# Heavy attention of a routed feed-forward block: paired queries, column tiles, null query on GpSimd, early gathers

### Which function is being tuned?

```python
x = x + 0.5 * L0_ffn(ln(x))
x = x + L0_attn(ln(x))
x = x + 0.5 * L0_ffn(ln(x))
x = x + 0.5 * L1_ffn(ln(x))          # run R1
x = x + L1_attn(ln(x))               # latent attention, run A
x = x + 0.5 * L1_ffn(ln(x))          # run R2

def L1_ffn(x):                        # H = 8 heads, DH = 64, NQ = 64, NKV = 128
    light = local_attn(ln(x), Wqkv, Wout_l)
    sq, iq = route(x, rt_q, NQ)       # 50 iterations, then top_k
    skv, ikv = route(x, rt_kv, NKV)
    xq, xkv = rms(x[br, iq]), rms(x[br, ikv])
    q = xq @ Wq.T
    k, v = split(xkv @ Wkv.T)
    v = v * skv                       # weight of each picked key token
    k, v = concat(null_k, k), concat(null_v, v)
    heavy = (softmax(q @ k.T * DH ** -0.5) @ v) @ Wout_h.T * sq
    out = broadcast(null_q, (b, n, d))
    out = out.at[br, iq].set(heavy)   # tokens that were not picked get null_q
    return out + light
```

### What was edited?

The heavy part is rearranged. The query projection runs once for two batches, with 128 columns instead of 64. The output projection writes its two halves as column tiles on 128 partitions and the put-back, now with 128 rows, adds them; it stands behind the values of the next batch. The weights of the picked keys are split into three bf16 parts, gathered as three columns by bf16 matmuls and summed on VectorE. The null query is no longer a row of the put-back: GpSimd multiplies it with a mask of the tokens that were not picked and adds it to x. The slots are turned at the end of the last light batch, and the first two gathers run inside the end of the light part. The put-back comes one batch later than before, and the order of the steps on each engine changes with it.

```diff
             def turn_slots():
 
-                pe.wait_ge(S["slots"], 3 * S["nth"] + 2)
+                pe.wait_ge(S["slots"], 3 * S["nth"] + 3)
                 for n, rows in enumerate((r_slot, r_w)):
                     for h in range(HALVES):
-                        ins = pe.transpose(bank[3][:, (2 * n + h) * ROUTES:(2 * n + h + 1) * ROUTES],
+                        ins = pe.transpose(bank[1][:, (2 * n + h) * ROUTES:(2 * n + h + 1) * ROUTES],
                                            rows[:, h * P:(h + 1) * P], c("ident", ROUTES)[:, 0:ROUTES])
...
+            def gather(b, parity):
+
+                pe.wait_ge(S["hot"], b + 1)
+                if b > S["first"] + 1:
+                    pe.wait_ge(S["w"], b)
+                    gather_weights(b, parity, bank[3][:, NKV + NQ:NKV + NQ + 3])
+                for h in range(HALVES):
+                    ins = pe.matmul(gathered_bank(S, b)[:, 0:NKV + NQ], y_all[:, (b - first) * HALVES + h, :],
+                                    h_hot[parity][:, h, :], start=h == 0, stop=h == 1)
+                ins.then_inc(S["x_psum"], 1)
+
+            def gather_weights(b, parity, to):
+
+                pe.wait_ge(S["hmark"], b + 1)
+                if b == S["first"]:
+                    pe.wait_ge(S["horder"], S["nth"] * (2 * B + 5) + 5)
+                wait(pe, S["hout"], b - 3)
+                for h in range(HALVES):
+                    ins = pe.matmul(to, h_mark[parity][:, h, :], h_parts[:, h, b - first, 0:3],
+                                    start=h == 0, stop=h == 1, skip_group_check=True)
+                ins.then_inc(S["w_psum"], 1)
+
+            def spread_slots(b):
+
+                wait(pe, S["x_done"], min(b, end - 2))
+                if b > first_of_all:
+                    pe.wait_ge(S["hback"], b)
+                pe.matmul(bank[4][:, 0:T], h_one[:, b - first:b - first + 1].to_broadcast([P, P]),
+                          h_slot[:], start=True, stop=True).then_inc(S["b_psum"], 1)
...
+            def heavy_q(b):
+
+                pe.wait_ge(S["xT"], b + 2)
+                pe.wait_ge(S["w"], b + 2)
+                for t in range(PAIRS):
+                    at = W_AT["h_q"][0] + t * P
+                    ins = pe.matmul(bank[3][:, t * 2 * NQ:(t + 1) * 2 * NQ].rearrange("p (n q) -> p n q", n=2),
+                                    w_sb[:, at:at + P], h_xT[:, :, NKV:NKV + NQ], start=True, stop=True)
+                ins.then_inc(S["q_psum"], 1)
+
...
@@ -2060,7 +2131,8 @@
                     turn_group(3)
                     route_scores()
                 if b == B:
-                    turn_slots()
+                    gather(S["first"], 0)
+                    gather(S["first"] + 1, 1)
                 if behind:
                     project_out(b - 1, 0)
                 if ahead:
@@ -2085,58 +2157,23 @@
                     turn_tops(b + 1, 0)
                 if behind:
                     project_out(b - 1, 1)
+                if b == B - 1:
+                    turn_slots()
                 if ahead2:
                     project_qk("q01", b + 2)
...
-            def gather(b, parity):
-
-                pe.wait_ge(S["hot"], b + 1)
-                for h in range(HALVES):
-                    ins = pe.matmul(bank[1][:, 0:NKV + NQ], y_all[:, (b - first) * HALVES + h, :], h_hot[parity][:, h, :],
-                                    start=h == 0, stop=h == 1)
-                ins.then_inc(S["x_psum"], 1)
-                for h in range(HALVES):
-                    ins = pe.matmul(bank[3][:, 0:1], h_hot[parity][:, h, 0:NKV], h_w[:, h, b - first:b - first + 1],
-                                    start=h == 0, stop=h == 1)
-                ins.then_inc(S["w_psum"], 1)
...
-            def project_q(b):
-                pe.wait_ge(S["w"], b + 1)
-                for t in range(PAIRS):
-                    at = W_AT["h_q"][0] + t * P
-                    ins = pe.matmul(bank[3][:, t * NQ:(t + 1) * NQ], w_sb[:, at:at + P], h_xT[:, NKV:NKV + NQ],
-                                    start=True, stop=True)
-                ins.then_inc(S["q_psum"], 1)
...
             def heavy_project_out(b):
+
                 pe.wait_ge(S["hoT"], b + 1)
+                pe.wait_ge(S["w"], min(b + 4, end))
+                if (b - first) % 2 == 0 and b + 2 < end:
+                    pe.wait_ge(S["kq"], keys_and_queries(b + 2))
                 for j in range(2):
                     for cc in range(2):
                         at = W_AT["h_o"][0] + (2 * j + cc) * D
-                        ins = pe.matmul(bank[7][0:NQ, 0:D], h_oT[:, j, cc * NQ:(cc + 1) * NQ], w_sb[:, at:at + D],
-                                        start=j + cc == 0, stop=j + cc == 2)
+                        rows = slice(cc * NQ, (cc + 1) * NQ)
+                        ins = pe.matmul(bank[3][rows, 0:D], h_oT[:, j, rows], w_sb[:, at:at + D],
+                                        start=j == 0, stop=j == 1, skip_group_check=True, tile_position=(0, cc * NQ))
                 ins.then_inc(S["hout_psum"], 1)
...
-            pe.wait_ge(S["cols"], S["nth"] + 1)
-            gather(first, 0)
-            project_k(first)
-            project_q(first)
+            heavy_k(S["first"], 0)
+            gather_weights(S["first"], 0, bank[2][:, 0:3])
+            gather_weights(S["first"] + 1, 1, bank[2][:, 3:6])
+            heavy_q(S["first"])
             pe.wait_ge(S["light"], S["last"])
             pe.wait_ge(S["zero"], FILLS * (S["nth"] + 1))
             pe.wait_ge(S["slots"], 3 * S["nth"] + 3)
-            project_v(first)
+            heavy_v(S["first"], 0)
 
             if ahead_of:
                 constants, latent_turn, latent_qk, latent_v = latent_prepare_tensor(pe, ahead_of)
@@ -2205,29 +2249,40 @@
 
                 n = b - S["first"] - 3
                 early = ahead_of and 0 <= n < EARLY
-                heavy_scores(b)
+                ahead2, behind2 = b + 2 < end, b - 2 >= S["first"]
+                heavy_scores(b, parity)
+                if last:
+                    heavy_turn_out(b - 1)
+                    put_back(b - 2, parity, b - 2)
+                    heavy_turn(b, 0)
+                    spread_slots(b - 1)
+                    heavy_project_out(b - 1)
+                    heavy_turn(b, 1)
+                    spread_slots(b)
+                    heavy_values(b)
+                    put_back(b - 1, 1 - parity, b)
+                    return
+                if behind2:
+                    put_back(b - 2, parity, b - 2)
+                heavy_k(b + 1, 1 - parity)
                 if early:
                     latent_turn(n)
+                if ahead2:
+                    gather(b + 2, parity)
+                heavy_turn(b, 0)
+                heavy_turn(b, 1)
+                if not first:
+                    spread_slots(b - 1)
+                if early:
+                    latent_qk(n)
+                if parity:
+                    heavy_q(b + 1)
+                heavy_v(b + 1, 1 - parity)
                 if not first:
                     heavy_turn_out(b - 1)
-                if not last:
-                    gather(b + 1, 1 - parity)
-                spread_slots(b)
+                heavy_values(b)
                 if not first:
                     heavy_project_out(b - 1)
-                heavy_turn(b, 0)
-                if not last:
-                    project_k(b + 1)
-                heavy_turn(b, 1)
-                if early:
-                    latent_qk(n)
-                if not last:
-                    project_q(b + 1)
-                if not first:
-                    put_back(b - 1, 1 - parity)
-                heavy_values(b)
-                if not last:
-                    project_v(b + 1)
                 if early:
                     latent_v(n)
                 if ahead_of and n in (-2, -1):
...
+            def mark(b, parity):
+
+                pool.wait_ge(S["hot"], b + 1)
+                if b - S["first"] >= 2:
+                    pool.wait_ge(S["w_psum"], b - 1)
+                at = b - S["first"]
+                pool.tensor_tensor(h_mark[parity][:], h_hot[parity][:, :, 0:NKV],
+                                   h_in3[:, at * HALVES:(at + 1) * HALVES].unsqueeze(2).to_broadcast([P, HALVES, NKV]),
+                                   ALU.mult).then_inc(S["hmark"], 1)
+
+            def lift(b):
+
+                at = b - S["first"]
+                xs = x[:, at * HALVES:(at + 1) * HALVES, :]
+                wait(pool, S["lifted"], 2 * b)
+                pool.tensor_tensor(h_lift[:], w("null_q").unsqueeze(1).to_broadcast([P, HALVES, D]),
+                                   h_unpicked[:, :, at:at + 1].to_broadcast([P, HALVES, D]), ALU.mult)\
+                    .then_inc(S["lifted"], 1)
+                pool.wait_ge(S["lifted"], 2 * b + 1)
+                pool.tensor_tensor(xs, xs, h_lift[:], ALU.add).then_inc(S["lifted"], 1)
+
+            mark(first, 0)
...
             def null_values(b, parity, first, last):
 
```

(193 more changed lines are left out.)

75 lines of the change are left out of this document (36 added, 39 removed).

### What did one profiled run look like?

The page is one execution under the profiler, slowest core; times in us unless marked ns, Lnnn a source line. Parts: engine busy times, 40 slices in busy tenths (PEclk is TensorE's granted clock), DMA queues, the critical chain, the costliest instruction groups (busy, mean ns, idle before and its releaser), DMA issues.

```text
span 828.7 us, 22195 instructions
## 1 busy us (share of the span) xinstructions
PE 775.5 (94%) x8758; PEld 539.9 (65%) x8758; DVE 574.7 (69%) x1616; ACT 402.6 (49%) x1004; POOL 179.7 (22%) x376
## 2 busy tenths in 40 slices
PE   4879999998989999998999799999999999998997
PEld 3845555555856777777787455555466777777885
DVE  4557787875674777676666778878775777776663
ACT  2535445451624454443454267777744454443443
POOL 6003553332010000000237145651200000000000
PEclk9999999997999999999999699999999999999998
DMA  6000000000000000000005303332000000000000
GB/s 237 1 0 1 2 2 1 2 1 1 0 2 2 2 2 3 3 2 2 2 11 136 85 21 99 97 101 76 3 2 2 4 2 2 2 2 2 15 14 26
DMA packets 13764, 20.07 MB, mean 24 GB/s; under 512 B 1504, under 2 KB 12128, under 8 KB 12256
## 3 DMA queue, kind: packets, MB, share of 16 engines
q1 hardware_dynamic: 13520, 18.48, 7.6%
q10 hardware_dynamic: 144, 0.20, 0.1%
HBM read 14.35 MB, written 4.19 MB: 22 GB/s over the span
## 4 chain that ended last, share of the span: by engine, by line
PE 84%; DVE 8%; ACT 5%; issue 2%; DMA 1%; SPq 0%; DVEq 0%; ACTq 0%
PE bank L1945 7%; PE bank L1865 7%; PE bank L1931 5%; PE bank L1185 4%; PE bank L1228 4%; PE bank L1908 4%; PE bank L1872 4%; PE bank L1971 4%; PE bank L1213 3%; PE bank L650 3%; PE bank L2177 2%; PE bank L337 2%; PE bank L662 2%; PE bank L2116 2%; PE bank L2129 2%
## 5 line engine op out<-in xcount | busy, mean ns | idle before, releaser
L1597 DVE TENSOR_REDUCE arena<-bank 128x2 f32<-128x512 f32 x128 | 86.1, 689 | 21.9 <-PE bank L1185 20.0
L1369 ACT ACTIVATE arena<-bank 128x512 f32<-128x512 f32 x128 | 75.6, 599 | 35.3 <-PE bank L1213 34.7
L2555 DVE TENSOR_REDUCE arena<-bank 128x4 f32<-128x768 f32 x64 | 61.2, 957 | 29.0 <-PE bank L1908 25.1
L2300 ACT ACTIVATE arena<-bank 128x768 f32<-128x768 f32 x64 | 51.9, 812 | 29.4 <-PE bank L1937 29.4
L2472 POOL TENSOR_TENSOR arena<-arena,c_sb 128x8 bf16<-128x8 f32 x32 | 7.3, 228 | 270.4 <-issue 234.6
L1865 PE MATMUL bank<-arena,w_sb 128*128 128x256 f32 x256 | 62.6, 384 | 0.7 <-ACT arena L2257 0.7
L1931 PEld LDWEIGHTS bank<-arena 64*64 64x64 f32 x1024 | 35.1, 132 | 32.2 <-issue 30.7
L1931 PE MATMUL bank<-arena 64*64 64x192 f32 (+1 forms) x1024 | 54.8, 309 | 0.7 <-ACT arena L2300 0.7
L1185 PE MATMUL bank<-arena 72*128 72x256 bf16 x256 | 52.2, 289 | 3.2 <-DVE arena L1597 3.0
L2263 ACT ACTIVATE arena<-bank 128x512 f32<-128x512 f32 x32 | 19.1, 598 | 72.2 <-PE bank L1865 72.2
L1865 PEld LDWEIGHTS bank<-arena,w_sb 128*128 128x128 f32 x256 | 45.5, 190 | 8.7 <-issue 2.5
(11 more groups left out here) (318 smaller groups left out, 1795.1 us busy)
## 6 DMA issues: line engine op xcount, KB each, us to landing
arena<-q_dram SPq DMA_DIRECT2D x24, 192.0 KB
arena<-k_dram SPq DMA_DIRECT2D x24, 192.0 KB
w_sb<-w_dram SPq DMA_DIRECT2D x2, 1538.5 KB, 10.7
q_dram<-arena SPq DMA_DIRECT2D x24, 64.0 KB, 2.8
k_dram<-arena SPq DMA_DIRECT2D x24, 64.0 KB, 2.1
x<-x_dram SPq DMA_DIRECT2D x4, 256.0 KB, 4.5
out_dram<-x SPq DMA_DIRECT2D x4, 256.0 KB, 2.3
arena<-arena SPq DMA_DIRECT2D x32, 4.0 KB
```

The lines of the kernel that those rows point to most:

```text
L1369: act.activation(a_pT[:, u % (2 * GROUP), :, :].rearrange("p k t -> p (k t)"), bank[2 + u % 2][:, :], ACT.Exp).then_inc(S["p"], 1)
L1597: dve.tensor_reduce(a_mx[:, i % 2, :, u % GROUP], bank[s % 2][:, :].rearrange("p (h k) -> p h k", h=HALVES), AX_X, ALU.max, negate=True).t ...
L2555: dve.tensor_reduce(S["light_memory"].mx[:, s, :, :, i].rearrange("p h j -> p j h"), two_banks(0)[:, :, 0:SPAN].rearrange("p j (h k) -> p ...
```

### What were the times without the change?

| | before |
|---|---|
| median of 3 executions | 829.09 us (826.36 to 829.78) |
| the profiled execution's own time | 830.87 us |
| its span | 828.7 us |
| PE busy | 775.5 us (94%) |
| PE weight loads (PEld) busy | 539.9 us (65%) |
| DVE busy | 574.7 us (69%) |
| ACT busy | 402.6 us (49%) |
| POOL busy | 179.7 us (22%) |
| chain that ended last | PE 84%, DVE 8%, ACT 5%, issue 2%, DMA 1% |

### Faster or slower?

The kernel now needs 1.3% less time.

| | before | changed |
|---|---|---|
| median | 829.43 us (826.36 to 831.65, 4 runs) | 818.8 us (817.03 to 819.83, 4 runs) |
| ratio, 95% interval | | 0.9872 (0.9836 to 0.9908) |
| the profiled execution, own time and span | 830.87 us, 828.7 us | 817.03 us, 815.2 us |

The two profiled spans lie 13.5 us apart, the medians 10.6 us; the profiled execution of the changed kernel is the fastest of its four.

The account below looks back on a forecast made before the run. The prediction took TensorE's own work to bound the heavy attention: 1.05 us a batch saved less 0.4 of waiting, 9 us over about 14 batches, plus 2.5 us in the openings, 11.5 us in all, giving 817.5 us (811 to 825).

Parts of the forecast that it names:

- TensorE sets the pace: Heavy attention of the second feed-forward run: TensorE is busy for all of 23.10 us in three batches, 7.70 us a batch.
- Paired queries save 0.40 us a batch: Query projection: one run for two batches costs about 0.45 us a batch instead of 0.84, saving 0.40.
- Column tiles take 0.55 us instead of 1.02: Output projection: four matmuls in a row take 1.02 us; as column tiles an estimated 0.55 us, saving 0.45.
- bf16 weights save 0.20 us: Weights' gather, 0.34 us: becomes two bf16 matmuls of three columns, an estimated 0.15 us, saving 0.20 a batch.
- 0.4 us a batch of new waiting, where the second turn of the probabilities needs all four exponentials: Turns of the probabilities: they now follow each other directly, the second needing four exponentials of 378 ns; 0.4 us waiting.
- 9 us over 14 batches: Heavy attention of both runs: net 0.65 us a batch over about 14 full batches gives 9 us.
- 2.5 us for the openings: Opening of each run: loses the gather and its copy, about 1.3 us with the shorter slot chain, so 2.5 us.
- The other side, a chain through the exponentials and GpSimd at over 7.7 us a batch: Heavy batches: maxima, exponentials and GpSimd's new work become the limit, delaying the latent stage; 832 us; slower given 0.05.

### Why was the prediction right?

The change made the kernel faster, 829.43 to 818.8 us (ratio 0.9872, 0.9836 to 0.9908), mainly because the heavy attention's pace is TensorE's own work, and the change took work from it. The forecast was 817.5 us. The last run shows the cause most cleanly, at full clock: its stretch from first to last scores shrank from 52.8 to 46.4 us, and with the query projection in runs of 64 columns again and the output projection in a row again, everything else of the change left in, it took 51.1 us. These two savings are 4.7 of the 6.4 us. The whole of that kernel took 833.23 us, 0.3% more than before the change; there the first run's stretch was 4.2 us longer than before the change, with a fallen clock (0.92 in the mean).

- **TensorE sets the pace.** Right. In the last run's stretch from first to last scores its work fell from 52.8 to 42.3 us, and the stretch from 52.8 to 46.4 us.
- **Paired queries save 0.40 us a batch.** Right. With the pairs undone, a call for two batches took 1.97 us instead of 1.13, which is 0.42 us a batch. The forecast price, 0.89 us a call like a key projection, was met by the one call that followed other matmuls without a wait; the others, behind a wait, took 1.13 us, and that difference belongs to the new waiting. Undone alone, this brought the kernel to 826.36 us (0.9962 against 0.9872, 7.5 us).
- **Column tiles take 0.55 us instead of 1.02.** Right: 0.52 us. Undone alone, the projection took 0.95 us and the kernel 824.16 us (0.9922 against 0.9872, 4 us, with intervals that overlap a little; 6.2 us between the profiled spans); 16 x 0.43 = 6.9 us would be the full price. The Trainium skill, in TensorEngine Tiling (Array Packing), Theoretical Speedup, gives up to 2x for a dimension of at most 64; by the trace it is 0.95 / 0.52 = 1.8.
- **bf16 weights save 0.20 us.** Right by the traces: on the chain the weights and the gather beside them went from 0.34 + 0.66 to 0.03 + 0.76 us, 0.21 less. No run changed this alone.
- **0.4 us a batch of new waiting, where the second turn of the probabilities needs all four exponentials.** This step failed in its place. There were 4.1 us of new waiting in the stretch (about 0.6 us a batch), but only 0.5 us of it at the turns. 3.2 us lay ahead of the paired query projection, which waited for VectorE's sum of the weights behind a comparison and half a pick. With that sum moved ahead of them the kernel took 812.66 us (0.9795), and the wait fell from 3.2 to 0.7 us. I had looked at the producer of the data and not at who has to empty the PSUM bank that the projection writes.
- **9 us over 14 batches.** Close: the two stretches gave 4.3 and 6.4 us. In steady batches of the last run the pace fell by 0.82 us (7.70 to 6.88), not by the 0.65 forecast: TensorE lost 1.38 us of work a batch and not 1.05, in exchange for 0.56 us of waiting. The three items make about 1.1 us of that; the rest lies in other groups, and no run takes it apart. In each stretch about 1.8 us were not saved but moved ahead of the first scores, with the second batch's gather, weights and queries. The first run gave less, because there GpSimd's order holds TensorE for 2.3 us (the norm's root stands behind the latent splits) and the clock falls behind that wait. Without the null query's work on GpSimd that wait stayed at 2.2 us, so this work is not its cause; with the root ahead of the splits it fell to 0.2 us, but a wait of 4.5 us came behind the last scores, and the kernel took 823.5 us. How much an order without either wait would give was not tried.
- **2.5 us for the openings.** Too high: up to the first scores 0.8 us were saved in the first run and 0.6 us in the last (from the last start of the latent stage's turned scores to the first scores 162.2 instead of 162.8 us), and the latent stage itself took 0.6 us longer. The forecast counted the first gather as gone. It had moved into the end of the light part, where TensorE still spends 1.61 us on two gathers, and the openings took on the second batch's share. In their place the ends of both runs were shorter by 1.2 and 0.8 us, which I had not counted.
- **The other side, a chain through the exponentials and GpSimd at over 7.7 us a batch.** It did not come: a batch of the last run took 6.88 us.

That the sum came so close to the median is partly luck: larger savings of work a batch and shorter ends, which were not forecast, stand against more waiting, smaller savings in the openings and the fallen clock in the first run.

### What carries over to other kernels?

Where one engine is busy for all of a loop's time, work taken from it counts at its own duration, until a wait appears; look for that wait at the buffer that the shortened step writes, and at the order in which another engine empties it. Moving one small operation there gave 6.1 us between the medians, beside 10.6 us for the whole change (3.5 beside 13.5 us between the profiled spans). An engine that is off the path (GpSimd in the first run) can get onto it by the order of its queue alone, and changing that order may only move the wait. A step that leaves a loop for its opening is moved and not saved, so judge a loop by its pace and not by its length.

### What did the runs show of the hardware?

A short wait of TensorE can cost more than its length, because the granted clock can fall behind it. In the changed kernel's first run (stretches, columns as above):

```profile
430.00:434.00 4.00, 4.00 (x59) 3.37 (x57) 1.47 (x4) 1.79 (x5) 3.69 (x6) 1.00 0.09 24
434.00:438.00 4.00, 1.65 (x11) 1.46 (x10) 2.73 (x8) 1.08 (x6) 3.51 (x9) 0.88 0.53 126
438.00:442.00 4.00, 4.00 (x20) 3.24 (x19) 1.32 (x6) 2.36 (x8) 3.69 (x6) 0.69 0.72 164
442.00:446.00 4.00, 4.00 (x54) 2.94 (x53) 2.71 (x8) 1.67 (x5) 1.64 (x3) 1.00 0.46 134
```

TensorE worked 1.65 of 4.00 us, and the next 4 us ran partly at the lower level, 1.2 GHz instead of 2.4; that cost 1.4 us of longer matmuls against the trace without it (51.29 against 49.89 us busy, the kernel without the null query). It is not sure to come: about the same wait, 2.2 us, was followed by a granted clock of 1.00 in that kernel and in the one with the queries apart. The Trainium skill, in TensorE: Matmul & The Clock Gate, section HAM oscillation, describes a kernel whose TensorE falls back to the lower clock in its waits for transfers; the first trace agrees, and the other two show that a wait of this length need not do it. I had not expected how long it can last: with the root put first the clock was at 0.50 for 25 us in which TensorE was busy for 20.90 us.
